# Routing of a mixture of experts placed among the filling steps of an attention pipeline, and a row of maxima turned one step earlier

### What is the reference?

```python
xn = layernorm(x)
# attention: 16 heads of 8, causal, relative positions clipped to 2
scores = (Qh @ Kh.T + Qh . rel_k[idx]) / sqrt(8)
attn = softmax(where(causal, scores, -1e9))
s = (attn @ Vh + attn . rel_v[idx]) @ W_o + b_o
# experts: 8, each token goes to the 2 with the highest probability
probs = softmax(xt @ gate_w + gate_b)
mask = one_hot(top_k(probs, 2)).sum(1)
out_e = relu(xt @ w1[e] + b1[e]) @ w2[e] + b2[e]
g = silu(sum_e(out_e * mask[:, e]))
out = x + s * g
```

### What does the change do?

The routing's constants become one array (three of its parts in bf16). The attention's bias steps on VectorE move into the first block. The routing moves from the end of the first block into the attention block: the logits and softmax ahead of the pipeline, the first choice at the end of step -3, the second at the start of step -2, the rest between the six parts of step -1. The shifted adds of the running count give way to matmuls: a column of counts for each 128 (tile, expert) pairs, widened by ScalarE, then one accumulated group of matmuls for the places and one for the totals. The number of tiles of an expert is rounded up by adding and taking away 2^23. In the running pipeline the first half's row of maxima has its three steps together in part 2, and its turn and copy are in part 3 ahead of the exponential step in place of part 4 behind it. Some waits for cleared tiles move to the first use, and pad rows are scattered in odd steps in place of even ones.

```diff
@@ constants
+    later = ((tile[:, None] == tile) & (row[:, None] < row)).astype(bf)
+    same = (tile[:, None] == np.arange(NEXP)).astype(bf)
+    before = np.triu(np.ones((P, P), np.float32), 1).astype(bf)
...
@@ first block, VectorE
-                    steps = [0]
...
-                    dve.wait_ge(lg_ps, NCH)
...
                     dve.wait_ge(wt_in, WT)
+                    dve.wait_ge(cst_in, 16 * NCST)
+
+                    nc.vector.tensor_tensor(key_bias[:], bias_col[:, 1:2], rk_col[:, 0:1], ALU.add).then_inc(bias_done, 1)
...
@@ attention, GpSimd
+                    if b == 0:
+                        pool.wait_ge(route, R_POS)
                     nc.gpsimd.tensor_copy(stage_pos[:], pos_all[:, bass.ds(b * TT, TT), :]).then_inc(tagged, 1)
...
@@ attention, ScalarE
-            act.wait_ge(bias_done, NBIAS)
-            act.wait_ge(zeroed, NZERO)
             nc.scalar.activation(xb[0][:], xnT[:, 0:LEAD + S], ACT.Copy).then_inc(xb_done, 1)
+            act.wait_ge(route, R_SHIFTED)
+            nc.scalar.activation(ex, logits, ACT.Exp).then_inc(ex_done, 1)
...
                     if s == 1 and on[0]:
                         max_copy(0, 1)
+                    if s == 3 and on[1]:
+                        max_copy(1, 0)
                     if on[0]:
                         step(s)
...
-                    if s == 4 and on[1]:
-                        max_copy(1, 0)
+                    if s == 3 and b == -2:
+                        act.wait_ge(count_ps, 1)
+                        nc.scalar.activation(counts_wide.rearrange("p (b m) -> p b m", m=P),
+                                             ps_count[:, :, None].to_broadcast([P, NBLK, P]), ACT.Copy).then_inc(counts_cp, 1)
@@ attention, VectorE
+            route_logits()
             dve.wait_ge(bias_ps, 1)
-            nc.vector.tensor_tensor(out_bias[:], X0[:, 0:E], bo_row[:], ALU.add).then_inc(bias_done, 1)
-            dve.wait_ge(bias_done, NBIAS)
-            dve.wait_ge(zeroed, NZERO)
+            nc.vector.tensor_tensor(out_bias[:], X1[:, 0:E], bo_row[:], ALU.add).then_inc(bias_done, 1)
+            route_softmax()
...
                 for s in range(NS):
+                    if s == 0 and b == -2:
+                        route_choice(1)
+                    if s == 0 and b == -1:
+                        route_tiles()
                     if on[1]:
                         max_step(s)
+                    if s == 0 and b == -1:
+                        route_place()
+                    if s == 1 and b == -1:
+                        route_chosen_places()
+                    if s == 2 and b == -1:
+                        route_positions()
+                    if s == 3 and b == -1:
+                        route_experts()
+                    if s == 4 and b == -1:
+                        route_pads()
...
                     if s == 2:
                         if on[1]:
-                            row_max_step(1, 0, 0)
+                            for i in range(3):
+                                row_max_step(1, 0, i)
                         if on[2]:
                             values(0)
-                        if on[1]:
-                            row_max_step(1, 0, 1)
                         if on[-1]:
                             out_step(0, 0)
                     if s == 3:
                         if on[1]:
-                            row_max_step(1, 0, 2)
                             near_differences(0)
...
+                    if s == 5 and b == -3:
+                        route_choice(0)
@@ attention, TensorE
+            def route_count():
+                pe.wait_ge(route, R_CHOSEN)
+                for i in range(NBLK):
+                    last = nc.tensor.matmul(ps_count[:, i:i + 1], chosen[:, i * P:(i + 1) * P], one_col, start=True, stop=True,
+                                            skip_group_check=True)
+                last.then_inc(count_ps, 1)
+
+            def route_prefix():
+
+                pe.wait_ge(counts_cp, 1)
+                nc.tensor.matmul(ps_ctx[:, 0:NT * NEXP], before, chosen, start=True, stop=False, skip_group_check=True)
...
                 def values(t):
...
+                    if t == 1 and on[1]:
+                        pe.wait_ge(mT_cp, b * 2 + 3)
...
@@ max_turn
                     if half == 0 and on[2]:
-                        pe.wait_ge(tok_ev, (b + 2) * 2 + 2)
+                        pe.wait_ge(tok_ev, (b + 2) * 2 + 1)
...
                     if s == 1 and on[0]:
                         max_turn(0, 1)
+                    if s == 3 and on[1]:
+                        max_turn(1, 0)
                     if on[0]:
                         exp_step(s)
...
-                    if s == 4 and on[1]:
-                        max_turn(1, 0)
+                    if s == 3 and b == -2:
+                        route_count()
+                    if s == 5 and b == -2:
+                        route_prefix()
```

More of the change, by code:

```diff
@@ L60 @@
 ROWS = MAXROW + 3
+NCST = 10 + 1 + 2 * (2 + NEAR) + 2 + 2
+NCOL = 1 + 2 + 1
+NBIAS = NCOL + 1 + NEAR + 4 + 1
+R_SHIFTED, R_CHOSEN, R_POS, R_ALL = 3, 19, 40, 47
 def both_blocks(st, a, b, h0=0, h1=H):
@@ L109, in shape_constants @@
     near[0:2, 0, 2] = NEG
+    row, tile = np.divmod(np.arange(P), NEXP)
+    later = ((tile[:, None] == tile) & (row[:, None] < row)).astype(bf)
+    same = (tile[:, None] == np.arange(NEXP)).astype(bf)
+    before = np.triu(np.ones((P, P), np.float32), 1).astype(bf)
+    packed = [a.view(np.float32) for a in (before, later, same, np.ones((P, 2), bf))]
+    route = np.concatenate(packed + [np.broadcast_to(np.arange(ntile, dtype=np.float32), (P, ntile)),
+                                     pad_no.astype(np.float32)], axis=1)
     return {
@@ L115, in shape_constants @@
         "c_dest": np.ascontiguousarray(ids.reshape(TOPK, tokens // P, P).transpose(2, 0, 1)),
[L116 to L119, removed]
+        "c_route": route, "c_pad_dest": (TOPK * tokens + pad_no).astype(np.uint32),
         "c_heads": np.ascontiguousarray(((np.arange(P) // (P // 2) * (H // 2) + np.arange(P) % (H // 2))[:, None]
@@ L175, in program @@
         heads = sb_up_to_1("heads", [P, H])
+        w_turn = sb_up_to_1("w_turn", [P, 2, E])
+        key_bias = sb_up_to_1("key_bias", [P, 1])
+        rel_col = sb_up_to_1("rel_col", [P, NEAR - 1])
+        rel_row = sb_up_to_1("rel_row", [P, NEAR, E])
+        value_bias = sb_up_to_1("value_bias", [P, 1])
+        value_wide = sb_up_to_1("value_wide", [P, P])
+        exp_banks = turned.enter_context(nc.psum_tensor("ps_exp", [P, 1024], F32))
+        ctx_banks = turned.enter_context(nc.psum_tensor("ps_ctx", [P, 1024], F32))
+        ps_l = exp_banks[:, 0:NT * NEXP].rearrange("p (t e) -> p t e", e=NEXP)
+        bias_done = sem("bias_done")
+        lg_ps = sem("lg_ps")
         cst_in = sem("cst_in")
@@ L240, in program @@
             xT_done = sem("xT_done")
[L241 to L248, removed]
+            WT = 16 * 9
             with nc.Block() as block:
@@ L349, in _ @@
[L349 to L404, removed]
@@ L426, in _ @@
-                    dve.wait_ge(route, steps[0])
-                    nc.vector.tensor_scalar(base[:], base[:], float(SLOT_T), None, ALU.mult).then_inc(route, one())
-                    over = [P, PADS, NEXP]
-                    nc.vector.tensor_tensor(pads_over[:], pad_no[:, :, None].to_broadcast(over),
-                                            pads_upto[:, None, :].to_broadcast(over), ALU.is_ge).then_inc(route, one())
-                    nc.vector.tensor_reduce(expert_no[:], experts_over[:], AX.X, ALU.add).then_inc(route, one())
@@ new lines, in _ @@
+                    dve.wait_ge(wt_in, WT)
+                    dve.wait_ge(cst_in, 16 * NCST)
+                    nc.vector.tensor_tensor(key_bias[:], bias_col[:, 1:2], rk_col[:, 0:1], ALU.add).then_inc(bias_done, 1)
+                    for i in range(NEAR - 1):
+                        nc.vector.tensor_tensor(rel_col[:, i:i + 1], rk_col[:, NEAR - 1 - i:NEAR - i], rk_col[:, 0:1], ALU.subtract
+                                                ).then_inc(bias_done, 1)
+                    nc.vector.tensor_tensor(value_bias[:], bv_col[:, 0:1], bv_col[:, 1:2], ALU.add).then_inc(bias_done, 1)
@@ new lines, in _ @@
+                    dve.wait_ge(bias_done, NCOL)
+                    nc.vector.tensor_copy(value_wide[:], value_bias[:].to_broadcast([P, P])).then_inc(bias_done, 1)
+                    for i in range(NEAR):
+                        nc.vector.tensor_tensor(rel_row[:, i, :].rearrange("p (h d) -> p h d", d=D),
+                                                rv_all[:, NEAR - 1 - i, None, :].to_broadcast([P, H, D]),
+                                                rv_all[:, 0, None, :].to_broadcast([P, H, D]), ALU.subtract).then_inc(bias_done, 1)
@@ L454, in _ @@
+                    for w in range(2):
+                        for a in range(2):
+                            cols = slice(a * E // 2, (a + 1) * E // 2)
```

(201 more changed lines are left out.)

107 lines of the change are left out of this document (10 added, 97 removed).

### Where does the old version spend its time?

One profiled execution on the slowest core, in us unless ns is written; L12 is line 12 of the kernel. 1 busy time (PEld: TensorE's weight loads), 2 busy tenths in 40 slices (PEclk: granted clock), 3 DMA queues, 4 the chain that ended last, 5 costly groups with the idle time before them and its releaser, 6 DMA issues. The chain is left out here.

```text
span 996.8 us, 21235 instructions
## 1 busy us (share of the span) xinstructions
PE 821.5 (82%) x7612; PEld 662.4 (66%) x7612; DVE 660.9 (66%) x1404; ACT 501.5 (50%) x917; POOL 554.5 (56%) x834
## 2 busy tenths in 40 slices
PE   2761468999999999999899988787999999999920
PEld 2760346666767676666666756555999999999910
DVE  6448366788878787878786877653555555555538
ACT  1120336777777777777777767462333333333322
POOL 0600426777777777677776776561555555555520
PEclk9999979999999999999999999997999999999965
DMA  9940275676766667676767667747422222222159
GB/s 225 179 98 0 59 133 135 142 167 152 168 156 155 165 150 171 140 172 143 170 141 171 139 153 164 174 133 210 139 70 75 73 67 75 72 69 74 51 222 301
DMA packets 190535, 135.90 MB, mean 136 GB/s; under 512 B 69976, under 2 KB 169720, under 8 KB 190432
## 3 DMA queue, kind: packets, MB, share of 16 engines
q1 hardware_dynamic: 127200, 86.63, 34.9%
q10 hardware_dynamic: 52480, 25.89, 11.6%
q0 software_dynamic: 10752, 22.03, 8.1%
HBM read 81.06 MB, written 52.24 MB: 134 GB/s over the span
## 5 line engine op out<-in xcount | busy, mean ns | idle before, releaser
L976 DVE TENSOR_REDUCE far_top<-ps_max 128x4 f32<-128x1024 f32 (+1 forms) x192 | 234.5, 1221 | 87.7 <-PE ps_max L1139 79.1
L813 ACT ACTIVATE probs<-ps_exp 128x1024 f32<-128x1024 f32 x192 | 196.7, 1025 | 150.4 <-PE ps_exp L1159 121.2
L1371 POOL DMA_INDIRECT outputs_dram<-y_sb,slots x142 | 148.7, 1047 | 133.7 <-DVE y_sb L1466 108.6
L785 POOL DMA_INDIRECT slots_dram<-stage,stage_pos x128 | 125.8, 983 | 61.2 <-issue 54.1
L1407 PEld LDWEIGHTS ps_y<-w_cur,hT 128*128 128x128 f32 x1136 | 137.8, 192 | 3.6
L1407 PE MATMUL ps_y<-w_cur,hT 128*128 128x128 f32 x1136 | 138.1, 275 | 0.0
L1395 PE MATMUL ps_h<-xT,w_cur 128*128 128x256 f32 x568 | 135.7, 382 | 0.0
L1395 PEld LDWEIGHTS ps_h<-xT,w_cur 128*128 128x128 f32 x568 | 103.3, 192 | 11.8 <-ACT xT L1422 0.4
L1429 ACT ACTIVATE hT<-ps_h,w_cur 128x256 f32<-128x256 f32 x142 | 59.6, 471 | 97.9 <-PE ps_h L1395 97.9
L1159 PE MATMUL ps_exp<-q_st,k_st 116*128 116x256 bf16 x512 | 80.2, 280 | 29.3 <-DMA q_st<-max_T 28.6
L749 POOL TENSOR_TENSOR pv_near<-near_v,p_near 128x144 f32<-128x144 f32 x192 | 77.5, 436 | 40.6 <-ACT p_near L886 40.2
(11 more groups left out here) (156 smaller groups left out, 1448.3 us busy)
## 6 DMA issues: line engine op xcount, KB each, us to landing
parts_dram<-parts ACTq DMA_DIRECT2D x64, 384.0 KB, 6.6
q_st<-parts_dram SPq DMA_DIRECT2D x64, 192.0 KB, 3.8
k_st<-parts_dram SPq DMA_DIRECT2D x64, 192.0 KB, 6.8
slots<-slots_dram SPq DMA_DIRECT2D x71, 129.0 KB, 2.2
stage<-xn_dram SPq DMA_DIRECT2D x64, 128.0 KB, 2.5
q_st<-parts_dram SPq DMA_DIRECT2D x64, 96.0 KB, 6.2
k_st<-parts_dram SPq DMA_DIRECT2D x64, 96.0 KB, 6.3
xn_dram<-xn_chunk SPq DMA_DIRECT2D x16, 256.0 KB, 6.4
```

Of the source, the lines that this page charges most:

```text
L785: nc.gpsimd.indirect_dma_start(xd, bass.IndirectOffsetOnAxis(ap=stage_pos[:, t, s:s + 1], axis=0), stage[:, s, t, :], None).then_inc(scatt ...
L813: nc.scalar.activation(probs[s][:], ps_exp[:], ACT.Exp, scale=RS).then_inc(exp_done, 1)
L976: nc.vector.tensor_reduce(far_top[:, t, w * g:w * g + w], ps_max[:].rearrange("p (h k) -> p h k", h=w), AX.X, ALU.max).then_inc(max_rd, 1)
L1371: nc.gpsimd.indirect_dma_start(yd, bass.IndirectOffsetOnAxis(ap=slots[u][:, t, E:].bitcast(U32), axis=0), y_sb[u][:, t, :], None).then_inc ...
```

### What were the times without the change?

| | |
|---|---|
| time, median of 3 | 993.73 us (991.23 to 994.89) |
| profiled execution's own time | 998.57 us |
| its span | 996.8 us |
| mean granted TensorE clock | 0.957 |
| busy PE / DVE / ACT / POOL | 82% / 66% / 50% / 56% of the span |

### Faster or slower?

The kernel now needs 4.4% less time.

| | before | after |
|---|---|---|
| time, median of 4 | 993.55 us (991.23 to 994.89) | 949.99 us (946.02 to 953.61) |
| profiled execution's own time | 998.57 us | 946.02 us |
| its span | 996.8 us | 944.2 us |
| busy PE / DVE / ACT / POOL | 82 / 66 / 50 / 56% | 87 / 70 / 53 / 59% |

The ratio is 0.9563, with a 95% interval of 0.952 to 0.9606: 43 us saved. The busy time of every engine is nearly what it was (VectorE 663.6 us against 660.9); only the idle time shrank. What follows reads places and waits from the profiles, and the worth of a part from the medians.

What follows compares the result with a forecast made beforehand. The prediction took VectorE's routing alone ahead of the attention, and TensorE's 0.72 us wait per batch for the maximum's rows, as the bounds. 993.7 - 26 (37 sooner, 11 given back) - 6 (running attention) = 962 us, range 946 to 975.

Steps and rivals of the forecast that it cites:

- The start: Ahead of the attention: its first copy follows the first stage at once, at about 69 us in place of 106.44, 37 us sooner.
- What the filling gives back: Filling before the first exponential matmul: the routing work moved there returns 11 us of the 37, net 26 us saved.
- The first term: Filling: logits and softmax delay the first near products by about 2 us, and the counting matmuls cost 2 us.
- The second: Last filling step, between the maxima: seven large routing steps at some 0.69 us and twenty-one small at 0.23, 9.7 us.
- The third: Last filling step: of the 9.7 us of routing work, perhaps 3 us hide in waits.
- The running attention: Each of 32 batches: the 0.72 us wait for rows goes, some 0.6 us stall at the turn comes; 0.2 kept, 6 us.
- The way to a slower kernel: Early turn's stall exceeds the removed one by 1 us per batch, filling returns 38 us: about 1021 us; slower, chance 0.02.

### Why the time came out below the forecast, still within its range

**The main cause.** The kernel became 43 us faster, 993.55 to 949.99 us, and about three quarters of that come from the routing, which VectorE no longer works through alone ahead of the attention. With the routing moved and the turn of the maximum's rows left where it was, the kernel took 959.37 us against 991.82 beside it, 32 us less (28 to 37 by the interval). With the early turn alone in the kernel before it took 982.65 us, 9 less (5 to 11). The product of the two ratios, 0.960, leaves little for an interplay (0.9563 measured).

**The start: forecast 37 us sooner, measured 39.8.** The forecast was that the attention's first copy follows the first block at once. It went from 106.44 to 66.68 us in the profiled executions. About 2 us of it are a first block that ended sooner; with the early turn alone in the kernel before, and so the old first block, it also ended about a microsecond sooner (first logits step at 67.35 in place of 68.60), so part of that is no work of the change. The bias steps did fit into VectorE's idle time.

**What the filling gives back: forecast 11 us, measured 5.2. This is the step that failed, by the size of one term.** The forecast added 4 us for logits, softmax and counting matmuls and 9.7 us of routing work in the last filling step, and took off 3 us that hide in waits.

- The first term, 2 us for logits and softmax and 2 for the counting matmuls, stands against 2.4 us by which the part up to the first maximum grew. The choices filled VectorE's gap of 9.61 us as forecast. Counted from the first copy, the last DMA of the first maximum's operands was issued 0.8 us later (18.9 against 18.1), not 2; from there to the maximum's first matmul it took 3.2 us in place of 1.5, with the counting matmuls running from 87.19 to 88.95 us in between. If the operands landed as fast as before, these cost 1.7 of their 2.
- The second, 9.7 us of routing work, was about right, by two errors that cancel: it kept VectorE busy for 9.2 us. The twenty-one small steps were priced at 0.23 us each, 4.8 in all, and took 3.5 (fifteen of them 0.17 each, partly overlapping); the seven large ones, priced at 4.8, took 5.7, as two took 1.12 and 1.21 us beside GpSimd's products.
- The third, 3 us hidden in waits, was the one mis-sized: the last filling step grew by only 2.8 us, so 6.4 of the 9.2 are hidden. VectorE's idle time there fell from 5.3 to 1.7 us, which is 3.6. The other 2.8 is attention work that no longer stands in this step beside the routing, above all the maximum of 1.2 us that now comes behind the first exponential matmul.

Part of the third term is the early turn's, which the forecast did not count in the filling. With the routing moved and the turn left where it was, the first exponential matmul stood 2.16 us for the rows and the filling gave back 6.8 us (44.6 against 37.8) in place of 5.2. With the early turn alone in the kernel before, the filling hardly changed (37.6).

That VectorE was the limit in the last filling step is shown: with the old running count done again at the start of that step, 5.2 us of work, the first exponential came 6.1 us later. TensorE's clock shows no such effect: the granted clock of that half was 0.64 against 0.77 before, but with the early turn alone it was 0.50 (1.2 GHz) through the whole filling, which took 37.6 us, no longer than before.

**The running attention: forecast 6 us, measured 5 to 11.** The mechanism was as foreseen. The wait of the exponential matmul for the rows went from 28.6 to 0.5 us, and TensorE now stands at the early turn for 18.6 us, 0.6 a batch as forecast, because the near values follow the three row steps on VectorE. The removed wait was sized by one row's 0.72 us, where 31 waits took 28.6, 0.92 each. The forecast's own two figures, 0.72 and 0.6, leave 0.12 a batch, 4 us, and it kept 0.2 without giving a reason; with 0.92 the same sum gives 0.92 - 0.6 = 0.3 a batch, about 10 us, which is what the runs show. Another wait that fell, that for the keys (11.4 to 3.1 us), is worth nothing: with the keys issued about 1 us later again it rose to 17.0 us and the kernel took 946.81 us, no slower, since the stand at the turn took it up (17.7 to 6.9 us).

The way to a slower kernel that the forecast named, a new stall a microsecond a batch longer than the old one and a filling that returns 38 us, did not come: 18.6 us took the place of 28.6, and GpSimd beside VectorE lengthened single steps only.

**What the profiles alone would have said.** The running stretch of the two profiled executions differs by 19.3 us, and TensorE's idle time in it by 18.9 (45.3 to 26.4), a neat account; but the runs with one part alone put the early turn at 9 us (982.65 against 991.82) and 11 us (959.37 against the 948.5 that the whole change would take beside it). With the old turn and the moved routing the stretch took 518.1 us, not 524.6. That the moved routing shortened it by 6 us is not likely: in the profiles it brings 40.2 us at the start and takes back 6.8 in the filling, 33.4, and the medians give it 32 in all, so little is left for the running stretch. The profiled execution of before was 5 us above its median, which would be about these 6 us. What makes one execution's stretch longer than another's was not tried, nor were the small changes that came with the routing, such as pad rows in odd steps, by themselves.

### What carries over to other kernels?

Small dependent work that stands alone before a pipeline can be laid into the pipeline's filling, where the engine waits anyway; price it by the idle time of that engine in each filling step, and look which of the pipeline's own steps there can move behind the first result. Once that idle time is used up, more work is paid in full (here 5.2 us of work, 6.1 us later). When a wait is removed by doing something earlier, look at what must now come before it on the other engines, and size the wait by its total over all batches and not by one row. Two waits that stand right behind each other on one engine are not two gains: here the longer first one (17.0 in place of 3.1 us) shortened the second (17.7 to 6.9) and left the time as it was.

### What did the runs show of the hardware?

A tiny VectorE step took four times as long beside a GpSimd one. The first row step, 128x16 values, took 0.72 us (261.57 to 262.29) when GpSimd's product of 128x256 values had begun at 261.53 and ran until 262.26; the same step of the other half, with no GpSimd arithmetic at that time, took 0.18 us:

```profile
269.53 0.18 DVE L1007 TENSOR_TENSOR max_parts<-far_top,near_top 128x16 f32<-128x16 f32 x1
```

Of the 64 first row steps of the kernel after, 29 took 0.72 us or more, and each of these overlapped a tensor_tensor of GpSimd; the other 35 took 0.17 to 0.21, most of them beside nothing or beside a scatter that GpSimd issues. The row step stands ahead of the turn for which TensorE waits: half a microsecond more on VectorE's way to the turn, where TensorE stood 0.33 us in the batch shown. The second choice's last two steps in the filling took 1.15 and 1.10 us for 128x512 values beside GpSimd's products (80.38 to 82.64), where the same sizes took 0.69 alone. The Trainium skill, "SBUF — State Buffer", section "Who interferes with whom", says that a VectorE instruction with two inputs in SBUF contends with a GpSimd instruction that reads SBUF; these rows agree, 0.72 against 0.18 us. Whether GpSimd's product moved elsewhere would shorten the stand at the turn was not tried.
